# First attention: threshold estimated from the spread of scores, final sums and values between other products, filler products, another order at the end

**Profiler page.** The page is one execution under the profiler, slowest core; times in us unless marked ns, Lnnn a source line. Parts: engine busy times, 40 slices in busy tenths (PEclk is TensorE's granted clock), DMA queues, the critical chain, the costliest instruction groups (busy, mean ns, idle before and its releaser), DMA issues.

```text
span 1036.9 us, 14828 instructions
## 1 busy us (share of the span) xinstructions
PE 911.6 (88%) x5090; PEld 621.6 (60%) x5112; DVE 682.3 (66%) x963; ACT 538.0 (52%) x941; POOL 312.0 (30%) x240
## 2 busy tenths in 40 slices
PE   6878787875999978879999999997899999788887
PEld 3434444443777646647888855885676468556665
DVE  3655554516899735547887756654998488458886
ACT  4545454533566533345555554444566456446664
POOL 4000000012455232253555201222463034405661
PEclk8556666668999989989999999999999999979999
DMA  7000000001010100010010000000111000101100
GB/s 250 1 2 1 1 1 2 1 1 46 24 46 23 61 0 2 1 61 30 31 61 0 31 1 1 2 2 31 31 31 41 0 1 1 33 10 41 40 0 21
DMA packets 7113, 24.93 MB, mean 24 GB/s; under 512 B 1424, under 2 KB 1808, under 8 KB 6800
## 3 DMA queue, kind: packets, MB, share of 16 engines
q1 hardware_dynamic: 7056, 24.19, 6.9%
HBM read 23.66 MB, written 0.52 MB: 23 GB/s over the span
## 4 chain that ended last, share of the span: by engine, by line
PE 66%; DVE 17%; ACT 7%; issue 6%; DVEq 1%; POOL 1%; another core or an unknown queue 1%; DMA 0%; ACTq 0%; SPq 0%; POOLq 0%
PE ps L774 6%; PE ps L776 5%; PE ps L775 5%; PE ps L590 5%; DVE hl L1726 4%; PE ps L580 4%; PE ps L788 4%; PE ps L790 3%; PE ps L789 3%; PE ps L357 2%; PE ps L435 2%; PE ps L453 2%; PE ps L405 2%; PE ps L501 2%; PE ps L674 2%
## 5 line engine op out<-in xcount | busy, mean ns | idle before, releaser
L1726 DVE TENSOR_TENSOR hl<-hb,hh 128x512 fp32r<-128x512 f32 x208 | 208.7, 1010 | 21.7 <-ACT hh L1128 20.5
L774 PE MATMUL ps<-xh,Wh 128*128 128x512 f32 x352 | 153.6, 436 | 9.5 <-DVE hb L1712 5.8
L1242 POOL CAST Wh<-W 128x512 fp32r<-128x512 f32 (+2 forms) x64 | 51.2, 800 | 335.5 <-PE ps L776 137.9
L776 PE MATMUL ps<-xh,Wl 128*128 128x512 f32 x352 | 140.8, 400 | 0.0
L775 PE MATMUL ps<-xl,Wh 128*128 128x512 f32 x352 | 140.1, 398 | 0.0
L1108 ACT ACTIVATE gs<-ps 128x512 f32<-128x512 f32 x112 | 67.0, 599 | 92.0 <-PE ps L776 92.0
L1128 ACT ACTIVATE hh<-hb 128x512 fp32r<-128x512 f32 x176 | 109.8, 624 | 7.9 <-DVE hb L1712 3.8
L1712 DVE TENSOR_TENSOR hb<-ps,gs 128x512 f32<-128x512 f32 x112 | 77.1, 689 | 43.0 <-ACT gs L1108 40.7
L1244 POOL TENSOR_TENSOR Wl<-W,Wh 128x512 fp32r<-128x512 f32 (+2 forms) x64 | 102.1, 1595 | 5.1
L788 PE MATMUL ps<-hh,Wh 128*128 128x512 f32 x208 | 85.0, 408 | 18.1 <-DVE hl L1726 18.0
L1252 POOL TENSOR_TENSOR x<-x,tt 128x512 f32<-128x512 f32 x56 | 79.4, 1419 | 67.4 <-DVE tt L1741 37.5
(11 more groups left out here) (228 smaller groups left out, 1624.5 us busy)
## 6 DMA issues: line engine op xcount, KB each, us to landing
W<-in_w SPq DMA_DIRECT2D x8, 768.0 KB, 4.3
W<-in_w SPq DMA_DIRECT2D x8, 576.0 KB, 3.8
W<-in_w SPq DMA_DIRECT2D x8, 512.0 KB, 3.3
W<-in_w SPq DMA_DIRECT2D x8, 384.0 KB, 3.0
wa<-in_wa SPq DMA_DIRECT2D x1, 2048.0 KB, 10.5
wa<-in_wa SPq DMA_DIRECT2D x1, 1024.0 KB, 12.5
x<-in_x SPq DMA_DIRECT2D x1, 512.0 KB, 3.6
wa<-in_wa SPq DMA_DIRECT2D x2, 256.0 KB, 4.5
```

Of the source, the lines that this page charges most:

```text
L774: pe.matmul(o, Wh[p][:, ws], xh[:, hs], start=True, stop=False)
L776: m = pe.matmul(o, Wl[p][:, ws], xh[:, hs], start=False, stop=True)
L1726: v.tensor_tensor(hl[:, i % 4, :], hb[:, i % 4, :], hh[:, i % 4, :].bitcast(F32), ALU.subtract).then_inc(hl_s, 1)
```

**Starting point.**

| What | Before |
|---|---|
| Median of three runs | 1040.13 us (1039.43 to 1040.48) |
| Profiled execution, own time | 1039.03 us |
| Profiled execution, span | 1036.9 us |
| TensorE (PE) busy | 911.6 us, 88% of the span |
| VectorE (DVE) busy | 682.3 us, 66% |
| ScalarE (ACT) busy | 538.0 us, 52% |
| GpSimd (POOL) busy | 312.0 us, 30% |
| Mean granted clock of TensorE | 0.893 |
| Chain of waits, TensorE / VectorE / ScalarE / issue | 66% / 17% / 7% / 6% |

**Reference program.**

```python
def sparsemax(x):
    x = x - jnp.max(x, axis=-1, keepdims=True)
    zs = -jnp.sort(-x, axis=-1)
    L = x.shape[-1]
    rho = jnp.arange(1, L + 1, dtype=x.dtype)
    cssv = jnp.cumsum(zs, axis=-1) - 1.0
    support = zs > cssv / rho
    k = jnp.maximum(jnp.sum(support, axis=-1, keepdims=True), 1)
    tau = jnp.take_along_axis(cssv, k - 1, axis=-1) / k.astype(x.dtype)
    return jnp.clip(x - tau, 0.0)
...
scores = jnp.einsum('bhqd,bhkd->bhqk', qh, kh) * scale   # 8 batches, 16 heads of 8, 128 queries, 77 keys
attn = sparsemax(scores)
out = jnp.einsum('bhqk,bhkd->bhqd', attn, vh)
...
x = x + jnp.tanh(g_xattn[0]) * _L0_xattn_ref(_layernorm(x), ctx_1024, ctx_1024, ...)
x = x + jnp.tanh(g_ffn[0]) * _L0_ffn_ref(_layernorm(x), ...)
```

**Change tried.** The threshold is estimated per query and head from the second moment of its scores: the centred keys are transposed and multiplied with themselves, the product is masked to the heads, multiplied with the queries, and summed within each head; ScalarE takes the root as Ln and Exp, GpSimd spreads it over the query columns, and two more products in `gaps` subtract it. A batch then takes three turns with a count, and the turn with the fixed formula is gone. The final sums of a batch are issued in the first turn of the next one, between the two units' `lower` products, and values, projection and flags stand in the same place of other turns. Where no such work stands there, filler products of 128x256 do; two more stand between the two units' sums. The verdict moves from behind the second step to the third turn, ahead of `step_down`. Behind the last batch the normalisation of the context is interleaved with the verdict, the residual connection and normalisation of the first half come before the last two batches' values, and the tables move from VectorE to GpSimd.

```diff
-GUESS = (-0.0336, 0.0332)
-EVALS = 4
+GUESS = (-0.035, 1.02)
+EVALS = 3
+TURNS = EVALS + 1
...
             def gaps(b, u):
...
                 for i in (2 * u, 2 * u + 1):
-                    m = pe.matmul(ps[0:SK, i, :], kc[rows, b, :], qm[rows, b % 4, :, :]..., start=True, stop=True)
+                    pe.matmul(ps[0:SK, i, :], kc[rows, b, :], qm[rows, b % 4, :, :]..., start=True, stop=False)
+                pe.wait_ge(gm_s, b + 1)
+                for i in (2 * u, 2 * u + 1):
+                    m = pe.matmul(ps[0:SK, i, :], minusb[rows, :], gm[rows, b % 4, :, :]..., start=False, stop=True)
...
+            def keys_turned():
+                for b in range(B):
+                    m = pe.transpose(ps[0:SK, 2 + b // 4, ...], kc[:, b, :], ident)
+            def keys_squared():
+                for b in range(B):
+                    m = pe.matmul(ps[:, b // 4, ...], kt[:, b, :], kt[:, b, :], start=True, stop=True)
+            def spreads_of_scores():
+                for h in range(2):
+                    for b in range(4 * h, 4 * h + 4):
+                        m = pe.matmul(ps[:, 2 + h, ...], cm[:, b, :], qb[:, b * S:b * S + S], start=True, stop=True)
+                for h in range(2):
+                    pe.matmul(ps[:, 6 + h, :], same[:], zq[:, h * HALF:h * HALF + HALF], start=True, stop=True)
...
+            def keep_warm(bank, n):
+                for i in range(n):
+                    pe.matmul(ps[:, bank, 256:512], warm[:, 0:128], warm[:], start=True, stop=True)
+            def window(b, e):
+                if e == 0:
+                    if b:
+                        final_sums(b - 1)
+                    else:
+                        keep_warm(7, 4)
+                elif b >= GROUP and b % 2 == 0:
+                    if e == 1:
+                        pe.wait_ge(y_s, 1 + b - GROUP)
+                        keep_warm(7, 3)
+                        flags(b // GROUP - 1)
+                    elif e == 2:
+                        sparse_values(b - GROUP)
+                    else:
+                        sparse_project(b - GROUP)
+                elif b >= GROUP:
+                    if e == 1:
+                        sparse_values(b - GROUP)
+                    elif e == 2:
+                        sparse_project(b - GROUP)
+                elif e < EVALS:
+                    keep_warm(7, 4)
...
             def attention_sparse():                      # TensorE
+                keys_turned()
                 sparse_queries()
+                keys_squared()
+                spreads_of_scores()
...
                     for e in range(EVALS):
-                        for u in range(2):
-                            sums(b, u, e)
-                        for u in range(2):
-                            lower(b, u, e)
-                        if b and b % GROUP == 0 and e == 1:
-                            flags(b // GROUP - 1)
-                        if b >= GROUP and e == 2:
-                            sparse_values(b - GROUP)
-                        if b >= GROUP and e == 3:
-                            sparse_project(b - GROUP)
-                    for u in range(2):
-                        sums(b, u, EVALS)
+                        sums(b, 0, e)
+                        keep_warm(5, 2)
+                        sums(b, 1, e)
+                        lower(b, 0, e)
+                        window(b, e)
+                        lower(b, 1, e)
+                    window(b, EVALS)
                     if b + 1 < B:
                         for u in range(2):
                             gaps(b + 1, u)
-                flags(B // GROUP - 1)
-                for b in range(B - GROUP, B):
-                    sparse_values(b)
-                    sparse_project(b)
-                layernorm(LN_C, ...)
+                final_sums(B - 1)
+                for u in (LN_C, LN_C + 1):
+                    center_unit(u)
+                flags(B // GROUP - 1)
+                for u in (LN_C, LN_C + 1):
+                    spread_unit(u)
+                center_unit(LN_F[0])
+                sparse_values(B - 2, 5)
+                sparse_values(B - 1)
+                spread_unit(LN_F[0])
+                sparse_project(B - 2)
+                sparse_project(B - 1)
+                center_unit(LN_F[0] + 1)
+                spread_unit(LN_F[0] + 1)
...
+            def sparse_guess(h):                         # ScalarE
+                act.activation(half, half, ACT.Ln, scale=8 ** -0.5 / SK, bias=tiny[:, 0:1])
+                act.activation(half, half, ACT.Exp, scale=0.5)
...
+            def sparse_guess(b):                         # GpSimd
+                if b % 4 == 0:
+                    g.tensor_scalar(half, half, GUESS[0] / GUESS[1], None, ALU.add)
+                g.tensor_tensor(gm[:, b % 4, :, :], sd[:, b * S:b * S + S]..., pick1..., ALU.mult)
...
             def attention_sparse():                      # VectorE
+                sparse_guess()
                 for b in range(B):
                     for e in range(EVALS):
                         for u in range(2):
                             rest(b, u, e)
-                            if e:
-                                inside(b, u, e)
+                            inside(b, u, e)
+                        if b >= GROUP and b % GROUP == 0 and e == 2:
+                            verdict(b // GROUP - 1)
                         for u in range(2):
                             step_down(b, u, e)
-                        if b and b % GROUP == 0 and e == 1:
-                            verdict(b // GROUP - 1)
                     for u in range(2):
                         rest(b, u, EVALS)
+                residual(0, 0)
                 verdict(B // GROUP - 1)
                 layernorm(LN_C)
-                tables()
+                ln_unit(LN_F[0])
+                residual(0, 1)
+                ln_unit(LN_F[0] + 1)
```

More of the change, by code:

```diff
@@ L132, in build @@
             oneb = sb_sparse("oneb", [128, 32], BF16)
-            junk = sb_sparse("junk", [128, 2, 256], BF16)
-            fl = sb_sparse("fl", [128, 2 * B])
-            o4 = sb_sparse("o4", [128, 512])
+            junk = sb_sparse("junk", [128, 512], BF16)
+            fl = sb_sparse("fl", [128, B])
+            o4 = sb_sparse("o4", [128, 2, 512])
+            same = sb_sparse("same", [128, 128], BF16)
+            kt = sb_sparse("kt", [SK, B, 128], BF16)
+            cm = sb_sparse("cm", [128, B, 128], BF16)
+            qb = sb_sparse("qb", [128, T], BF16)
+            zq = sb_sparse("zq", [128, T], BF16)
+            sd = sb_sparse("sd", [128, T])
+            gm = sb_sparse("gm", [128, 4, 4, 128], BF16)
+            minusb = sb_sparse("minusb", [128, SK], BF16)
+            warm = sb_sparse("warm", [128, 256], BF16)
             fz = sb_sparse("fz", [96, 2048])
@@ L357, in layernorm_centers, with center_unit, spread_unit @@
                     pe.matmul(ps[:, ln_banks(u)[0], 0:n], center, src, start=True, stop=True).then_inc(c_ps, 1)
+            def center_unit(u):
+                src, _, n, _, _ = LN[u]
+                pe.matmul(ps[:, ln_banks(u)[0], 0:n], center, src, start=True, stop=True).then_inc(c_ps, 1)
+            def spread_unit(u):
+                n = LN[u][2]
+                pe.wait_ge(sq_s, u + 1)
+                pe.matmul(ps[:, ln_banks(u)[1], 0:n], mean, sq[:, u % 2, 0:n], start=True, stop=True).then_inc(var_ps, 1)
             def layernorm_spreads(u0):
@@ L553, in sparse_inputs @@
                         m.then_inc(vall_ps, 1)
+            def keys_turned():
+                pe.wait_ge(kc_s, 1)
+                pe.wait_ge(ln_s, 2)
+                for b in range(B):
+                    m = pe.transpose(ps[0:SK, 2 + b // 4, b % 4 * 128:b % 4 * 128 + 128], kc[:, b, :], ident)
+                    if b % 4 == 3:
+                        m.then_inc(kt_ps, 1)
             def sparse_queries():
@@ L559, in sparse_queries @@
                     pe.matmul(ps[:, 6 + h, :], wa[0][:, 0:128], xn[:, h * HALF:h * HALF + HALF], start=True, stop=True).then_inc(qall_ps, 1)
+            def keys_squared():
+                pe.wait_ge(kta_s, 1)
+                pe.wait_ge(ktv_s, 1)
+                for b in range(B):
+                    m = pe.matmul(ps[:, b // 4, b % 4 * 128:b % 4 * 128 + 128], kt[:, b, :], kt[:, b, :], start=True, stop=True)
+                    if b % 4 == 3:
+                        m.then_inc(cc_ps, 1)
+            def spreads_of_scores():
+                for h in range(2):
+                    pe.wait_ge(cm_s, h + 1)
+                    pe.wait_ge(qb_s, h + 1)
+                    for b in range(4 * h, 4 * h + 4):
+                        m = pe.matmul(ps[:, 2 + h, b % 4 * 128:b % 4 * 128 + 128], cm[:, b, :], qb[:, b * S:b * S + S], start=True, stop=True)
+                    m.then_inc(cq_ps, 1)
+                for h in range(2):
+                    pe.wait_ge(zq_s, h + 1)
```

(183 more changed lines are left out.)

59 lines of the change are left out of this document (24 added, 35 removed).

**Forecast.** The bound was taken to be a chain of short operations handing over in the first attention, not one engine. Loop 48, clock 8 and end 12 us less, set-up 8 us more: 60 us less, 980 us, range 962 to 1,000.

**Outcome.** Faster: a run takes 3.6% less time than it did.

The changed kernel takes 1001.99 us, the median of four runs (998.91 to 1005.31), against 1039.82 us before: a ratio of 0.9636, 95% interval 0.9594 to 0.9678, faster by 38 us. The profiled execution after is the run of 998.91 us, with a span of 996.8 us (1036.9 before) and a mean granted clock of 0.931 (0.893 before).

The account below looks back on a forecast made before the run.

Parts of the forecast that it names:

- the end: Behind the loop, flags to the router's product: 30.49 us to become about 18 us, so 12 us less.
- the set-up: Ahead of the first gaps: the threshold estimate is a new serial chain, about 8 us more.
- the term for the loop: Eight batches of the first attention: 6 us less per batch, 48 us, plus 8 us from TensorE's clock.
- 6 us off each batch: Per batch: crude step's 2.40 us nearly all gone, tail 3 us less, verdict 1.2 us less, about 0.6 us back.
- 1 us for the clock: In the loop: fillers add TensorE activity; if part rises to the higher clock, another 1 us less per batch, 8 us.
- fillers and moved work at 0.6 us per batch: In each batch of the loop: fillers and moved work cost about 0.6 us back.
- The tail from pT to the next clip: In each batch: 4.94 us to become about 2 us by moving final sums and projection between later products, 3 us less.
- The verdict was to be mostly hidden: Turn where the verdict holds VectorE: hidden behind the sums, about 3 us in three of eight batches, 1.2 us per batch.
- The long loop on VectorE: If three turns leave a residual above the bound, one group runs 80 turns, about 1,100 us more; slower's chance 0.05.

**Why the prediction was wrong.**

The change was forecast to take 980 us (962 to 1,000) and took 1001.99 us, down from 1039.82 us. The direction held, and so did the terms for the end and the set-up; the term for the loop was too large.

**What made it faster.** The main cause is a shorter loop over the eight batches of the first attention: 156.6 us from first clip to last pT in place of 192.1 us. Three things carry that, and they are not additive. With the threshold estimate undone and the crude first turn put back, the kernel took 1021.25 us, so the estimate is worth 19 us; the profiled runs show 10.5 us of it up to the end of the loop. With the final sums, values, projection, flags and the fillers beside them put behind both lowering products instead of between them, it took 1029.57 us, 28 us more. Filler products added alone to the old kernel took it from 1044.39 to 1023.02 us, 21 us. They overlap because order and fillers both act on TensorE's granted clock: its mean over the loop was 0.59 before, 0.76 in the change, 0.57 with the work put behind, 0.89 in the old kernel with fillers. Next to the loop, the new order at the end gave 13 us by the traces; in the old kernel with fillers alone that stretch still took 33.9 us.

**What was right.** The end was forecast at 12 us less: 35.55 us from the last pT to the router became 22.30 us. The set-up chain of the estimate was forecast at 8 us more and cost 5.8 us. A batch at the upper clock level looks as short as expected, 17.2 to 17.4 us where the old loop had a mean of 24.0 us, but part of that is the clock: in the old order with fillers alone, batches at 1.00 took 19.2 and 19.7 us.

**The step that failed.** I took 6 us off each batch alike, read from a batch that ran at a granted 0.63, and added 1 us for the clock, 56 us in all; the loop gave 35.5 us, from 10.4 us less in the third batch to 1.1 us more in the fourth. The failing step was to put fillers and moved work at 0.6 us per batch and to treat the clock as a small extra. At the upper level, where VectorE and ScalarE carry most of the chain, the moved work of the sixth batch still stands in it with 2.9 us (final sums 1.04, values 0.99, projection 0.89). At the lower level TensorE carries the chain itself, busy 22.47 of 24.26 us in the fourth batch, and the same work stands in it with 5.1 us (1.86, 1.87 and 1.37), and the fillers with 0.54 us a pair; before the change that work stood in the chain of the fourth batch with 4.7 us (1.13, 1.87 and 1.71), so at this level the move took nothing off. The fourth and eighth batches, at 0.59 and 0.57, took 24.3 and 25.0 us, no less than the old ones (23.2 and 24.0 us at 0.65 and 0.64). Near the clock of before, at 0.68 in the kernel with fillers added in the verdicts, the even batches from the fourth on took 0.5 to 1.9 us less than before, not 6. The clock was mis-sized in the same step: the sixth batch, with the same work at 0.91, took 18.76 us, so it is worth some 6 us in one batch. The tail from pT to the next clip, forecast to fall from 4.94 to about 2 us, took 2.2 to 2.8 us in four batches and 5.4 to 6.4 us in the three behind a verdict.

**What the clock did.** The falls that were followed came behind stretches in which TensorE had little or nothing to do: in the set-up of the estimate (idle for 1.4 and 1.7 us), in the verdicts (1.9 to 2.3 us), in the thin first turns. Once down it could stay so with products in flight almost throughout: from 85.5 to 100.5 us TensorE was busy for 14.6 of 15.0 us at 0.50. Filling the verdicts alone changed nothing in the time (1002.20 us): the clock then fell in the next first turn. Filling all of these stretches gave 980.61 us, with every batch of the profiled run, the fastest of four, at 1.00 and a loop of 136.3 us. The loop is then 20.4 us shorter than in the change, and the forecast had it 20.5 us shorter. As the added products compute nothing that is used, this shows the shortfall to be what the clock costs. The two medians, 21 us apart, stand beside different medians of the kernel before (1039.82 and 1044.39 us); by the ratios to these the gap is 2.4%. That this run lands on the number forecast is chance, as its kernel has more fillers than the change.

The Trainium skill, in "TensorE: Matmul & The Clock Gate", Part 1, "What's actually happening", says that activity releases a throttle that is the default. The run with all idle stretches filled agrees; in the 15 us above, busy time alone did not release it. Two levels are what the stretches here show, 0.50 and 1.00, with mixtures only where it turns. The same section of the Trainium skill says "For modeling, the ramp penalty is <1% of a typical kernel span". That is one ramp; here the clock fell again and again, and filling the idle stretches took 980.61 against 1001.99 us, about 2%.

What makes the clock fall is not settled by idle time alone. Ahead of the loop, the kernel before and the kernel with the crude turn back have the same two idle stretches of 1.35 and 1.90 us; the clock fell to 0.50 behind them in the first kernel and stayed at 1.00 in the second.

**A smaller miss.** The verdict was to be mostly hidden behind the sums. It is not: its reduction starts when the sums are nearly done, VectorE steps 1.9 to 2.2 us later, and TensorE waits 1.9 to 2.3 us, three times in the loop. Its stop itself did not get shorter by the move (1.8 to 2.2 us before); only its place changed.

**The other side.** The long loop on VectorE that a residual above the bound would start, forecast at about 1,100 us more, does not appear in the trace.

**What to carry to other kernels.**

In a latency-bound loop, price moved work at both clock levels: work that costs 2.9 us of a batch at the upper level here cost 5.1 us at the lower one. Read a saving from rows at one level only as a saving at that level. Look at the granted clock batch by batch, not as a mean, and ahead of each drop look for the stretch in which TensorE had little to do. Filling one such stretch may only move the drop to the next, so fill them together, and place the fillers where TensorE would wait anyway.

**What was not expected of the hardware.**

The same kernel differs from run to run by more than the kernel before does: without fillers 1002.35 to 1016.19 us, the old kernel beside it 1038.52 to 1042.10 us. The granted clock stayed at 1.00 for two whole batches, 20.6 to 55.3 us, in the run with the crude turn back, which has no set-up chain; in the change the loop began at 0.50 and rose only at about 34 us. The missing chain does not explain it, as the kernel before and the old kernel with fillers have none either, and their loops began at 0.50.
